# Attention loops: the preceding step's value products placed between the two pairs of score products

### What is the reference?

```python
q, k, v = (proj(Wq), proj(Wk), proj(Wv))            # B, H, S, 16
scores = jnp.einsum('bhqd,bhkd->bhqk', q, k) / jnp.sqrt(jnp.float32(dk))
attn = jax.nn.softmax(scores, axis=-1)
out = jnp.einsum('bhqk,bhkd->bhqd', attn, v)
...
x = x + _L0_attn_ref(_layernorm(x, axis=-1), ...)    # 1024 keys
x = x + _L0_xattn_ref(_layernorm(x, axis=-1), ctx_1024, ...)  # 77 keys
x = x + _L0_ffn_ref(...)
x = x + _L1_attn_ref(...)                            # 1024 keys
x = x + _L1_xattn_ref(...)                           # 77 keys
x = x + _L1_ffn_ref(...)
```

### Which lines change?

Inside a step the order on TensorE was: first pair of scores, items up to quarter 1, second pair, items up to quarter 2, value products of the step before, items up to quarter 4. It becomes: first pair, items up to quarter 1, value products of the step before, items up to quarter 2, second pair, items up to quarter 3, items up to quarter 4. The products, their number and their waits are the same. The loop is shared by all four attentions.

```diff
                         mm.then_inc(s["sc"], 1)
-                        max_items(a.lead(n, pr + 1, ready))
-                    if n:
-                        values(n - 1)
+                        max_items(a.lead(n, 2 * pr + 1, ready))
+                        if n and pr == 0:
+                            values(n - 1)
+                            max_items(a.lead(n, 2, ready))
                     max_items(a.lead(n, 4, ready))
                 values(total - 1)
```

### What does the profiler show before the change?

One profiled execution on the slowest core, in us unless ns is written; L12 is line 12 of the kernel. 1 busy time (PEld: TensorE's weight loads), 2 busy tenths in 40 slices (PEclk: granted clock), 3 DMA queues, 4 the chain that ended last, 5 costly groups with the idle time before them and its releaser, 6 DMA issues.

```text
span 1887.6 us, 23521 instructions
## 1 busy us (share of the span) xinstructions
PE 1497.2 (79%) x8319; PEld 815.9 (43%) x8319; DVE 1179.4 (62%) x2202; ACT 877.5 (46%) x1309; POOL 279.3 (15%) x346
## 2 busy tenths in 40 slices
PE   1699999998538873991798999999958873878898
PEld 1243333332423463881344333333433462666566
DVE  7398889994866550104588899989355563444233
ACT  1317777778123620220323777777534521655222
POOL 3001111000001003005320100000001005524200
PEclk7799999999867976996879999999987976989999
DMA  4731466300037132531470222320078146876100
GB/s 157 172 108 19 93 149 153 73 1 2 1 83 141 20 112 80 174 116 54 101 196 1 35 35 35 40 30 2 1 157 179 19 121 205 268 222 202 47 14 23
DMA packets 126980, 171.91 MB, mean 91 GB/s; under 512 B 22903, under 2 KB 92523, under 8 KB 126736
## 3 DMA queue, kind: packets, MB, share of 16 engines
q1 hardware_dynamic: 111440, 138.60, 31.4%
q0 software_dynamic: 15424, 31.80, 5.3%
HBM read 100.73 MB, written 69.29 MB: 90 GB/s over the span
## 4 chain that ended last, share of the span: by engine, by line
PE 52%; DVE 24%; issue 8%; DMA 7%; ACT 4%; POOL 2%; SPq 2%; POOLq 0%; ACTq 0%; DVEq 0%
PE ps L627 13%; DVE arena L1153 13%; PE ps L574 10%; PE ps L649 4%; PE ps L749 3%; PE ps L760 3%; PE ps L844 3%; PE ps L865 3%; PE ps L795 2%; PE ps L586 2%; ACT arena L974 2%; PE ps L803 2%; PE ps L494 1%; DMA arena<-leaf_in 1%; DVE x L1283 1%
## 5 line engine op out<-in xcount | busy, mean ns | idle before, releaser
L1153 DVE TENSOR_REDUCE arena<-ps 128x2 f32<-128x1024 f32 (+2 forms) x800 | 675.5, 887 | 118.3 <-PE ps L574 63.1
L974 ACT ACTIVATE arena<-ps 128x1024 f32<-128x1024 f32 (+1 forms) x576 | 559.1, 1023 | 278.8 <-PE ps L649 276.6
L574 PE MATMUL ps<-k_stack,q_stack 48*128 48x512 f32 x1024 | 312.2, 484 | 69.2 <-DVE arena L1153 41.9
L627 PE MATMUL ps<-arena 128*32 128x512 f32 x2304 | 312.9, 615 | 4.0 <-ACT norm L966 2.5
L574 PEld LDWEIGHTS ps<-k_stack,q_stack 48*128 48x128 f32 x1024 | 126.6, 187 | 366.8 <-DVE arena L1153 313.5
L649 PE MATMUL ps<-q_stack,k_stack 50*128 50x512 f32 x1024 | 251.6, 431 | 5.1 <-DVE arena L1240 2.2
L1580 POOL DMA_DIRECT2D q_stack<-arena x128 | 66.0, 522 | 725.5 <-DVEq L1182 702.2
L649 PEld LDWEIGHTS ps<-q_stack,k_stack 50*128 50x128 f32 x1024 | 126.8, 187 | 49.1 <-ACT arena L974 31.5
L494 PE MATMUL ps<-ident,norm 128*128 128x128 f32 x192 | 43.9, 396 | 109.4 <-DVE norm L1093 108.8
L627 PEld LDWEIGHTS ps<-arena 128*32 128x32 f32 x2304 | 46.0, 108 | 91.8 <-issue 67.4
L494 PEld LDWEIGHTS ps<-ident,norm 128*128 128x128 f32 x192 | 34.6, 216 | 116.6 <-issue 108.9
(11 more groups left out here) (225 smaller groups left out, 1988.6 us busy)
## 6 DMA issues: line engine op xcount, KB each, us to landing
arena<-in_moe_w SPq DMA_DIRECT2D x16, 1024.0 KB, 8.0
q_stack<-q_parts SPq DMA_DIRECT2D x192, 64.0 KB, 5.5
k_stack<-k_parts SPq DMA_DIRECT2D x96, 128.0 KB, 6.2
leaf_in<-arena POOLq DMA_DIRECT2D x3, 4096.0 KB, 17.0
arena<-q_parts SPq DMA_DIRECT2D x96, 128.0 KB, 5.1
arena<-leaf_in SPq DMA_DIRECT2D x45, 256.0 KB, 3.6
leaf_out<-arena SPq DMA_DIRECT2D x45, 256.0 KB, 2.8
q_parts<-arena SPq DMA_DIRECT2D x16, 512.0 KB, 8.8
```

The costliest lines, as they stand in the source:

```text
L574: mm = pe.matmul(ps[:, bank + c - first, :], queries(a, gi, j, False, qc * CH + qt * P, P), keys(a, gi, j, False, kc * CH, CH), start=True ...
L627: mm = pe.matmul(ps[32 * j:32 * j + 32, 4, :], va[:, t, h * VW:h * VW + 32], probs[n % 2][:, j, :], start=(kt == 0), stop=(kt == a.ktiles ...
L974: act.activation(probs[n % 2][0:a.krows, 2 * pr:2 * pr + 2, :], ps[0:a.krows, 2 * pr:2 * pr + 2, :], ACT.Exp, scale=scale)\
L1153: dve.tensor_reduce(dst, src, AX.X, ALU.max).then_inc(s["mfree"], 1)
```

### How fast was the old version?

| what | value |
| --- | --- |
| time, median of 3 runs | 1893.03 us (1892.84 to 1899.62) |
| the profiled execution | 1889.37 us, span 1887.6 us |
| busy in the span: TensorE, VectorE, ScalarE | 1497.2, 1179.4, 877.5 us |
| span 190 to 415 us (self attention): VectorE's reductions (L1153) | 196.8 us busy |
| the same stretch: weight loads of maximum products (L574) waiting for VectorE (L1153) | 98.7 us, 128 times |

### What was predicted before the run?

The prediction took a loop of at least 2.80 us a step to bound the attentions; 33 us in the bodies, 12 without items and 13 in cross attention sum to 58, taken a little lower: 1946 us, range 1908 to 1982.

### Faster or slower?

The kernel now needs 6.0% more time.

The kernel became slower: 2013.76 us (2005.71 to 2026.08, 4 runs) against 1896.32 us, a ratio of 1.0605 with a 95% interval of 1.0558 to 1.0652. That is 117 us more, outside the range of the forecast. The profiled execution took 2026.08 us (span 2024.3 us) and is the slowest of the four, that of the kernel before is the fastest of its own, so the stretches differ by more than the medians do.

The account below looks back on a forecast made before the run.

Parts of the forecast that it names:

- The direction: Whole kernel: slower by over 0.5%, given a chance of 0.84; within 0.5% had 0.07, faster 0.09.
- the loop: Attention steps: second score pair, exponential, value products, then the next score pair, 2.80 us a round at least.
- the term for the body: Self attention steps with items: 0.08 us over today's 2.72, with waits some 0.15 us for 222 steps, 33 us.
- VectorE's waits: Inside the loop in the body: may add as much again as the 0.08 us a step.
- the item between the value products and the score pair: In the loop: about 0.6 items of 0.23 us a step, adding 0.14 us.
- The steps that have no items left: Where items have run out: from 2.0 to about 2.6 us a step, some 20 steps, 12 us.
- Cross attention: Copy in the loop at every step: steps of 2.6 to 3.5 us may grow 0.4 us, 32 steps, 13 us.
- The other side: Attention steps: items beside value products keep VectorE fed, step falls to 2.6 us, 1875 us; faster by over 0.5%: 0.09.

### Why was the prediction wrong?

**What was forecast.** The forecast was 1946 us, slower by 53 us, with 1908 to 1982 as range, because the new order closes a loop once a step. The direction and the loop were right. The measured 2013.76 us is 117 us over before, more than twice the forecast, and outside the range.

Below, a step is four heads against one tile of keys, an item a maximum product for VectorE, a group the 8 steps of a self attention up to one copy of the sums; the body is 13 groups, and the tail is the last two, in most of whose steps no items are left.

**The main cause of the slowdown: the loop.** Value products need the second exponential of the step before. Before, the next second score pair stood ahead of them, so ScalarE had input while they ran. Now the pair stands behind them: exponential 1.03 us, value products 1.07, second score pair 0.45, with 0.06 us of issue between them, 2.61 us a round, and 2.84 us where an item stands ahead of the pair. With the value products taken two steps late, so that they no longer need the exponential that has just run, in the same place and with the same items, the 13 full groups of the first self attention took 286.6 us, against 306.6 as changed and 274.6 before, the last two (here with one step less, as the copy comes a step later) took 36.4 instead of 57.6, and the kernel 1944.89 us. The same longer lag with the old order took 274.7 and 35.6 us in these stretches, so the lag by itself changes nothing in the body. The loop thus explains 20 of the 32 us that the first body lost, 21 of the second's 30, and all but about 1 us of the 41 us of both tails, the part that came with the clock included.

**The failed step: the term for the body, a floor compared with a mean that was itself read too high.** The prediction put a loop of 2.80 us beside a mean step of 2.72 us and added 0.08, then as much again for VectorE's waits: 0.15 us over 222 steps, 33 us. That term was too small by half: measured were 0.31 us a step in the 104 steps of the first body, 62 us for both bodies. The steps before aren't alike. They alternate: about 3.24 us when TensorE waits for a wide reduction, 2.70 for a narrow one, and 2.13 when it catches up. The loop lifts the short ones to 2.62 us at least, the middle ones to about 2.84, and the long ones stay as they are, since their wait for VectorE is a different one. Before, 41 of 109 steps between 150 and 440 us were 2.1 to 2.3 us long, after, none of 98 is under 2.5. Lifting 41 steps by 0.48 us gives, as an estimate, 20 us, which is what the longer lag gave back. A floor near or below the mean of before still costs much. The mean itself was read too high: its window opened 9.1 us ahead of the first exponential, and without that a step took 2.64 us. Set against that, the loop of 2.80 us costs 0.16 us a step, and with as much again for VectorE's waits, which was a guess, the sum comes near the measured 0.31: the reading of the mean alone made up the gap in this term, while the way in which a floor costs was missing.

**The second missed term in the body: VectorE's supply.** The prediction counted the item between the value products and the score pair as a cost alone, 0.14 us in the loop. It does cost: in 31 of 98 rounds it makes 2.84 us out of 2.62. But left out there and issued behind the pair, it made the body slower still, 314.3 us against 306.6, and the kernel 2042.71 us, since value products and scores then both pass before VectorE gets it. What remains without the loop, 12 and 9 us in the bodies, comes from the value products' place between the pairs; by what mechanism wasn't isolated. VectorE's idle time ahead of reductions in 225 us of the body was 41.4 us after, twice the 19.8 us of before; with the value products two steps late in the same place it was 25.4 us, so most of the doubling goes with the loop.

**The third: the clock.** The steps that have no items left were forecast at 2.6 us against 2.0, 12 us in all. At full clock that was about right: in one tail of the kernel without the item behind the value products the clock stayed at 2.4 GHz, and the last eight steps took 20.16 us, 2.52 each, against 15.66 before. But in the changed kernel's profile the granted clock fell to 0.50, 1.2 GHz, in both tails, and the same steps took 29.20 us: both tails together lost 41 us. With unused products that keep TensorE busy in its waits the last two groups of each self attention took 43.9 and 45.4 us instead of 57.6 and 57.1, so that in this profile about 25 of the 41 us are the clock and about 15 the loop itself. The profiled execution is the slowest of the four, and what the clock cost in the others isn't known. In both tails the clock fell about 1 us after TensorE had stood idle for 1.63 us, ahead of the steps without items. The kernel before stands idle as long at the same places; in its first self attention the clock stayed at 1.00, in its second it fell there too (0.50 from 1326.2 to 1329.6 us) and was 1.00 behind it. So the loop seems to keep the clock down rather than to bring it down: TensorE does more in the steps that follow before the change (13.94 us busy in 15.66) than with the loop at full clock (12.94 in 20.16). That is not shown beyond doubt, as one tail with the loop stayed at full clock. The Trainium skill, "TensorE: Matmul & The Clock Gate", Part 1, says that a gate passes all or half of the 2.4 GHz pulses by how busy the engine has recently been; the two levels of 1.00 and 0.50 in these traces agree.

**The rest.** Cross attention was forecast 13 us slower and measured 18: with the copy of the sums in the loop at every step, its last steps went from 2.29 to 3.31 us, at full clock. Of the 16 us of the profiled difference that lie elsewhere, 6 are in the first steps of the four attentions (63.8 against 58.1 us from the first exponential to the first copy), and 10 in stages that the diff doesn't touch, 7 of them behind the last attention; no run isolated them. Putting the old order back only in the steps without items gave 1976.05 us, with tails as before (37.5 and 37.8 us) and bodies as changed: the two losses are separate.

**The other side.** The strongest argument for a faster kernel was that items on both sides of the value products would keep VectorE fed. The order of before has items on both sides as well, and VectorE's idle time doubled instead of falling. The step of 2.6 us that it hoped for would also have been only 0.04 us below the 2.64 us of before.

### What carries over to other kernels?

When one engine's work is moved ahead of another piece in its queue, write down the shortest round through all engines that the new order closes, and set it against the distribution of the steps, not their mean: here a round of 2.62 us slowed down steps of 2.64 us on the mean, because it took away the ones that caught up. Take the steps from the first event of the loop, too: a window that opens 9 us early made 2.64 us into 2.72. Work that waits for the most recent result of another engine belongs behind everything that feeds that engine, or one step further back with one more buffer, though here the latter gave back only 20 of 32 us as long as the place stayed. Then look at the stretches where the engine is least loaded: a new wait there can cost the clock as well, and then everything TensorE does in them is slower.

The Trainium skill, "Perfetto Trace Analysis", Optimization Strategy, advises to find the gaps on the engine in question and what releases them. Here that shows the loop in one line: weight loads of the value products waited 5.1 us for exponentials in the 225 us from 200 to 425 us of the kernel before, and 39.9 us in the same window after.

### What did the runs show of the hardware that was not expected?

- In the changed kernel the granted clock fell to 0.50 at 484.9 and at 1423.5 us, 0.6 and 1.2 us after an idle time of TensorE of 1.63 us, the longest since the loop began, and stayed down for the rest of the tail. In the changed kernel and in the one without the item behind the value products, three of four such tails fell and one, with the same order of products, stayed at 1.00: that kernel's last eight steps took 20.16 us in one self attention and 29.20 us in the other, in the same execution.
- Eight products a step whose results nobody reads made the tail faster, by 9.0 us in eight steps, and the kernel no slower: 2003.78 against 2013.76 us, with ranges that overlap (1997.52 to 2010.04 and 2005.71 to 2026.08).
- At the half clock the eight value products of a step held TensorE for 1.86 us instead of 1.00, and the exponential started 0.84 us after its score pair (494.39 to 495.23) instead of 0.61, while the exponential itself stayed at 0.97 us.
